# Copying the high halves of q and k from ScalarE's own DMA queue

### What is the reference?

```python
xn = layer_norm(x, norm_w, norm_b)
q = (xn @ q_w + q_b).reshape(Bx, Tx, H, -1)      # k and v alike
att = jnp.einsum('bnhl,bmhl->bnmh', q, k)
att = jax.nn.softmax(att + (1.0 - mask) * -1000000.0, axis=2)
y = jnp.einsum('bnmh,bmhl->bnhl', att, v).reshape(Bx, Tx, Dx)
e = jax.nn.silu(emb) @ emb_w + emb_b
scale, shift = jnp.split(e[:, None, :], 2, axis=2)
h = layer_norm(y, sb_norm_w, sb_norm_b) * (1.0 + scale) + shift
return x + jax.nn.silu(h) @ out_w + out_b
```

### Which lines change?

ACT itself issues the two copies of each high half, after a wait for its own evacuation; SyncE issues the one copy of the low half where it issued three. The counts on the stack semaphores stay as they were. The helper that numbers the evacuations moves up unchanged.

```diff
         STACK_DMAS = 2 * 3 + 1
+        HIGH_ROWS = {"q": (0, 2), "k": (0, 1)}
+        LOW_ROW = {"q": 1, "k": 2}
+
+        def stack_rows(n, row, g):
+            dst = {"q": q_stack, "k": k_stack}[n]
+            return dst[DH0 * row:DH0 * row + DH0, g, :, :].bitcast(F32)
...
-            def stack(n, g):
-                parts = {"q": (0, 1, 0), "k": (0, 0, 1)}[n]
-                dst = {"q": q_stack, "k": k_stack}[n]
-                for row, part in enumerate(parts):
-
-                    sp.dma_start(dst[DH0 * row:DH0 * row + DH0, g, :, :].bitcast(F32),
-                                 stage[n][:, part, :].bitcast(F32)).then_inc(stack_in[g], DMA)
+            def stack_low(n, g):
+                sp.dma_start(stack_rows(n, LOW_ROW[n], g), stage[n][:, 1, :].bitcast(F32)).then_inc(stack_in[g], DMA)
...
                     sp.wait_ge(work_read, use(b, g, "q", last)[1] + 1)
-                    stack("q", s_g)
+                    stack_low("q", s_g)
...
                     sp.wait_ge(work_read, use(b, g, "k", last)[1] + 1)
-                    stack("k", s_g)
+                    stack_low("k", s_g)
...
+            def stack_high(what, g, highs):
+
+                act.wait_ge(hi_done, highs)
+                for row in HIGH_ROWS[what]:
+                    act.dma_start(stack_rows(what, row, g), stage[what][:, 0, :].bitcast(F32)).then_inc(stack_in[g], DMA)
...
                             act.wait_ge(stack_in[p_g], DMA * STACK_DMAS * (p_b + 1))
                             static, number = use(b, g, what, last)
                             high_of(what, (g + 2) % NG, number, static)
+                            stack_high(what, (g + 2) % NG, high_count(b, g, "qk".index(what)))
```

More of the change, by code:

```diff
@@ L254, in step_of, with high_count @@
             return b * NG + g
+        HIGHS = 2 * NG + TT
+        def high_count(b, g, i):
+            return TT + 4 + HIGHS * b + (2 * g + (TT if g > 1 else 0)) + i + 1
         STACK_DMAS = 2 * 3 + 1
+        HIGH_ROWS = {"q": (0, 2), "k": (0, 1)}
[3 more added lines that the diff above has]
+            return dst[DH0 * row:DH0 * row + DH0, g, :, :].bitcast(F32)
         order = {n: dict(src=by_head, dst=as_by_head) if n in "qk" else {} for n in "qkv"}
@@ L348, in _ @@
                     sp.wait_ge(work_read, TT + 2 * g + i + 1)
-                    stack(n, g)
+                    stack_low(n, g)
             sp.wait_ge(film_full, 1)
@@ L767, in _ @@
                     n += 1
+                    stack_high(what, g, n)
             copy_film(0)
@@ L986, in finish_film @@
                     dve.tensor_tensor(film_b[i][:, :, :], film_b[i][:, :, :], film_c[:, i, :, :], ALU.add)
-            HIGHS = 2 * NG + TT
-            def high_count(b, g, i):
-                return TT + 4 + HIGHS * b + (2 * g + (TT if g > 1 else 0)) + i + 1
             def step(b, g, last=False):
```

### What does the profiler show before the change?

One profiled execution on the slowest core, in us unless ns is written; L12 is line 12 of the kernel. 1 busy time (PEld: TensorE's weight loads), 2 busy tenths in 40 slices (PEclk: granted clock), 3 DMA queues, 4 the chain that ended last, 5 costly groups with the idle time before them and its releaser, 6 DMA issues. The chain is left out here.

```text
span 3022.6 us, 43763 instructions
## 1 busy us (share of the span) xinstructions
PE 2785.9 (92%) x13890; PEld 1948.9 (64%) x13890; DVE 1914.1 (63%) x3292; ACT 1223.7 (40%) x2040; POOL 1338.6 (44%) x582
## 2 busy tenths in 40 slices
PE   6998899899889989988998968999999999999997
PEld 3555555555455555555555536888888888888886
DVE  5665665665566566556656546677777777677674
ACT  2444444444444444444444442333333333333332
POOL 0354545555554555555455532333333333333332
PEclk8999999999999999999999979999999999999999
DMA  7445545444554544455454440111111111111110
GB/s 214 93 68 89 88 70 86 77 82 74 88 88 69 87 78 82 75 88 88 69 87 64 69 140 32 47 46 46 46 46 46 46 46 46 46 46 46 46 31 28
DMA packets 114915, 211.44 MB, mean 70 GB/s; under 512 B 12408, under 2 KB 14508, under 8 KB 114876
## 3 DMA queue, kind: packets, MB, share of 16 engines
q1 hardware_dynamic: 114876, 210.94, 35.2%
HBM read 74.87 MB, written 34.18 MB: 36 GB/s over the span
## 5 line engine op out<-in xcount | busy, mean ns | idle before, releaser
L862 DVE TENSOR_REDUCE negmax<-max_bank 128x1 f32<-128x512 f32 x1024 | 682.2, 688 | 519.8 <-PE max_bank L497 519.6
L728 ACT ACTIVATE probs<-exp_bank 128x512 f32<-128x512 f32 x1024 | 598.7, 595 | 707.4 <-PE exp_bank L512 700.5
L271 POOL TENSOR_TENSOR probs_sum<-probs_sum,probs 128x2048 f32<-128x2048 f32 x126 | 577.2, 4581 | 224.7 <-ACT probs L728 222.8
L497 PE MATMUL max_bank<-k_stack,q_stack 98*128 98x512 f32 x1024 | 459.8, 453 | 127.0 <-DMA k_stack<-k_stage 87.5
L271 POOL TENSOR_TENSOR probs_sum<-probs 128x2048 f32<-128x2048 f32 x63 | 288.8, 4584 | 639.8 <-PE sums_bank L537 549.0
L497 PEld LDWEIGHTS max_bank<-k_stack,q_stack 98*128 98x128 f32 x1024 | 198.8, 196 | 426.7 <-issue 240.8
L512 PE MATMUL exp_bank<-q_stack,k_stack 100*128 100x512 f32 x1024 | 421.5, 423 | 23.7 <-ACT probs L728 23.5
L523 PE MATMUL y_bank<-probs,v_sb 128*32 128x512 f32 x2048 | 289.2, 638 | 0.7 <-ACT probs L728 0.7
L512 PEld LDWEIGHTS exp_bank<-q_stack,k_stack 100*128 100x128 f32 x1024 | 196.6, 195 | 109.2 <-ACT probs L728 71.8
L1489 POOL TENSOR_TENSOR sT_lo<-silu,sT_hi 128x512 fp32r<-128x512 f32 x128 | 172.9, 1371 | 176.0 <-DVE sT_hi L1604 176.0
L1270 PE MATMUL b_work<-ident,area 128*128 128x128 f32 x1536 | 192.8, 280 | 23.2 <-DVE area L1573 11.6
(11 more groups left out here) (203 smaller groups left out, 5326.4 us busy)
## 6 DMA issues: line engine op xcount, KB each, us to landing
q_stack<-q_stage SPq DMA_DIRECT2D x192, 256.0 KB
k_stack<-k_stage SPq DMA_DIRECT2D x192, 256.0 KB
x_sb<-in_x SPq DMA_DIRECT2D x16, 1024.0 KB, 5.3
yT_scratch<-y_stage SPq DMA_DIRECT2D x64, 256.0 KB
area<-yT_scratch SPq DMA_DIRECT2D x16, 1024.0 KB, 5.2
area<-in_x SPq DMA_DIRECT2D x64, 256.0 KB, 2.7
out_x<-result SPq DMA_DIRECT2D x64, 256.0 KB, 2.0
mask_bias<-mask_bias_scratch SPq DMA_DIRECT2D x16, 256.0 KB, 3.3
```

The costliest lines, as they stand in the source:

```text
L271: eng.tensor_tensor(probs_sum[:, :, :], so_far, probs[:, mt, :, :], ALU.add).then_inc(probs_added, 1)
L497: pe.matmul(max_bank[m % 2][:, :], q_stack[0:ROWS_MAX, g, j, nt * P:(nt + 1) * P], k_stack[0:ROWS_MAX, g, j, :], start=True, stop=True).th ...
L728: act.activation(probs[:, mt, j, :], exp_bank[k % 2][:, :], ACT.Exp).then_inc(exp_done, 1)
L862: dve.tensor_reduce(negmax[:, m:m + 1], max_bank[m % 2][:, :], AXX, ALU.max, negate=True).then_inc(max_done, 1)
```

### What were the times without the change?

| | before |
|---|---|
| median time | 3028.05 us |
| profiled execution: time / span | 3024.44 / 3022.6 us |
| TensorE busy | 2785.9 us (92%) |
| VectorE busy | 1914.1 us (63%) |
| ACT busy | 1223.7 us (40%) |
| GpSimd busy | 1338.6 us (44%) |
| hardware DMA queue, share of 16 engines | 35.2% of the span |
| granted TensorE clock, mean | 0.958 |

### Faster or slower?

Change in run time: -2.2%.

The kernel with the change takes 2959.61 us (median of 4 runs, 2957.52 to 2963.97) where the one before took 3027.56 us beside it: a ratio of 0.978, with a 95% interval of 0.9763 to 0.9797. That is 68 us less, inside the range of the prediction, and half as much again as its sum of 45 us.

A forecast was written before the change was run, and what follows sets the result against it. The prediction took TensorE to bound the attention part, held up once a step by copies. Shorter waits 43 us plus clock 10 less ACT's issues 8 gave 45 us saved: 2983 us, range 2945 to 3025.

The forecast's parts named there:

- its sum of 45 us: Whole kernel: 43 us from shorter waits plus 10 from the clock less 8 for ACT's issues.
- That TensorE is held up by the copies: First max-score matmul of the next head group: 33 waits in 64 steps, 87.5 us; earlier issue saves about 43 us.
- the last landing follows k's issues and moves by 1.4 us in every step: Copies into the stacks: two of three leave about 1.4 us earlier, and the whole train moves by about as much.
- one step: Step read for the forecast: k's high half ready at 683.54 us, low half at 685.03, TensorE going on at 695.41.
- The clock: TensorE in the attention part: shorter stalls should cost less time at the lower clock, perhaps 10 us.
- ACT's issues: Four issues a step on ACT, 2.5 us, delay exponentials; 0.25 us allowed in each of 31 steps without a wait, 8 us.
- The strongest way to a slower kernel: ACT's issues delay exponentials every step while saturated engines keep the landing in place: some 50 us slower, 3078 us; slower 0.13.

### Why was the prediction right in direction and short in size?

The main cause, shown: the copies start earlier, and above all those of q. With the early start on SyncE's queue alone, ACT issuing nothing, the kernel took 2962.0 us against 2959.6 with the change and 3027.0 before; with ACT's queue but the copies no earlier, 3016.7. With only q early it took 2973.7, with only k early 3015.2. TensorE's waits for the stacks fell from 87.5 us in 33 waits to 35.8 in 17.

All of the gain lies in the attention phase. It ended at 1769.4 us before and at 1702.4 after, and what follows it took 1253.2 and 1253.3 us. This is the phase before, then after (length; busy time of TensorE's matmuls, its weight loads, VectorE, ACT and GpSimd; granted clock, share of the DMA engines, GB/s):

```profile
0.00:1769.40 1769.40, 1583.50 (x7370) 922.42 (x7370) 1068.73 (x1684) 802.55 (x1377) 883.04 (x212) 0.94 0.50 85
...
0.00:1702.40 1702.40, 1563.70 (x7370) 913.55 (x7370) 1066.06 (x1684) 796.93 (x1377) 883.81 (x212) 0.96 0.51 88
```

So the 67.0 us are 47.2 us less idle time of TensorE (185.9 to 138.7) and 19.8 us less busy time for the same 7370 matmuls.

The Trainium skill, page "DMA: Bandwidth & Descriptors", section "Issuing engines are not separate DMA queues", says that transfers issued from several engines run on the same 16 DMA engines and that only the issuing time is saved. The trace agrees nearly: a second queue without an earlier start was worth about 10 us of 68.

Two steps of the four of each sequence matter here: the normalising step, in which VectorE also normalises the x of the next sequence, and the step behind it. Point by point:

- **That TensorE is held up by the copies, and that issuing sooner takes part of that away: right.** 51.7 us of waits went (87.5 - 35.8), where the prediction's sum had 43.
- **That the last landing follows k's issues and moves by 1.4 us in every step: wrong, and near the mark partly by luck.** It was read from one step, the one behind the normalising step, and from the wrong copies. The waits fell by 2.2 us each there (15 waits, 61.8 to 29.4 us) and by 1.2 us each in the normalising step (16 waits, 21.5 us in all, then one of 1.9). The six copies land 2.1 us apart in one train, q ahead of k, so two bounds hold. Where q sets the landing, as in both steps of the kernel before, the last landing was 15.5 to 16.5 us behind the first issue of q, over all eight kernels that were run. Where q has left early enough, as in the normalising step after the change, it was 8.1 to 8.2 us behind the first issue of k. In the step behind the normalising one the train that begins with q decided, before and after; the forecast of 1.4 us came near there because q moved by as much as k did (1.5 us; the landing went from 11.7 to 10.0 us behind the writing of k's high half). With only k early, 1.5 us sooner, half of the last copy's increments landed when they had before (9.4 to 9.5 against 9.6 us), and the last of them 1.0 us sooner (10.7).
- **What one step hid.** In the normalising step VectorE was busy with x, and the low half of q was ready 4.1 us behind the high one. There q's first copies left 3.7 us sooner in relation to k, the landing moved by 2.5 us (10.7 to 8.2), and nearly all of that step's waits went. Its period, from one evacuation of q to the next, fell by 2.0 us, that of the step behind it by 1.9; times 16 sequences that is 62 of the 68 us.
- **The store of y between q and k, which the prediction left out.** Its semaphore moved four times at its landing, where that of a stack moves 16 times for each copy, as many as the core has DMA engines; so it seems to use four of them. In the step behind the normalising one it landed, in the kernel before, 5.3 to 5.7 us behind the writing of k's high half, and four of the last copy's 16 increments came 1.8 us behind the rest (11.7 against 9.9). With only q early the store landed 1.6 us sooner (4.1), so did those four (10.1), and the other twelve only 0.3 us (9.6). In the normalising step after the change the store was in at 1.5 us, ahead of k's first copy (3.9), and no increment of a copy came more than 0.4 us behind its first. So the last landing in the step behind seems to hang on four engines that still have the store ahead of k. This is argued and not shown: the traces don't say which engine an increment comes from, no run left the store out, and with only k early the four came 0.6 to 1.0 us sooner though the store had not moved.
- **The clock, for which the sum had 10 us: half of what it was.** The granted clock in the stretch from 200 to 1600 us was 0.95 before and 0.97 after. In the attention phase the time at its lower level (1.2 GHz) fell from 201 to 123 us, and TensorE was busy for 158 and 116 us of it; TensorE's idle times ahead of it had become shorter. At half the clock these 42 us cost 21 us, and the busy time of the same matmuls did fall by 19.8 us. It is also why the gains don't add up: q early in the normalising step alone took 3010.2 us and everything else early 3009.5, each about 19 us less than before and both still at 0.95; the two together gave 68, not 38. In those two traces TensorE's idle time in the attention phase fell by 17.2 and 20.5 us, but its busy time rose by 4.3 and 6.1 us, where with both early it fell by 19.8. Why the clock stays up longer only with the early start in both steps was not tried in a run.
- **ACT's issues, for which the sum took off 8 us: too much.** ACT stood idle 1.35 us behind each pair of its issues (median), but TensorE's matmuls waited only 3.0 us more for exponentials (23.5 to 26.5 us, the lines below; 23.6 with SyncE issuing all copies early). TensorE's weight loads, which overlap its matmuls, waited longer for exponentials at the exponential scores (71.8 to 82.6 us) and shorter at y (30.9 to 5.6). The strongest way to a slower kernel was that these issues hold back the exponentials in every step, some 50 us on the wrong side; the delay on ACT is real, but little of it reached TensorE, and the landing did move.

```profile
PE exp_bank L512 <- ACT probs L728: 23.5, 50, 0.7
...
PE exp_bank L520 <- ACT probs L742: 26.5, 64, 0.7
```

Together, in the profiled executions: 51.7 us less waiting for the stacks, 3.0 us more for exponentials and 1.5 us more of other idle time make the 47.2 us; with the 19.8 us of busy time that is 67.0 us, against 68 in the medians.

### What carries over to other kernels?

When a consumer waits for a batch of copies, ask for each producer when its first copy could leave, in every kind of step, not only for the one that is issued last: a copy that waits for data it doesn't need delays the whole train behind it. To issue each piece when it is written brings this on one queue as well as on two. A mean share of the DMA engines that dips is not a gap: look at when the pieces land, and at what else was issued between them. To tell a shorter wait from a faster clock, compare TensorE's idle time and its busy time for the same matmuls.

### What did the runs show of the hardware?

- Copies of 256 KB within on-chip memory, queued one behind the other, landed 2.1 us apart (about 125 GB/s), on one queue or two.
- The store of y, also 256 KB, moved its semaphore four times at its landing, a copy of a stack 16 times. Behind the store, in the step after the normalising one of the kernel before, four of the 16 increments of each copy of k came 1.3 to 2 us after the other twelve.
- Earlier copies for k with q of the normalising step still late made that step longer: its period was 27.92 us (k alone early) and 28.29 (all else early), 27.58 before, and its landing came 11.5 and 11.6 us behind the writing of k's high half, 10.7 before. Behind the first issue of q the landing stayed where it was (16.3 and 15.8 us, 16.4 before).
- An issue cost ACT 0.6 us (1.21 for two), what it cost SyncE (1.88 for three). ACT stood idle 1.35 us (median of 64 pairs for q, and the same of 64 for k) between the writing of a high half and its next instruction, yet TensorE's matmuls waited only 3.0 us more for exponentials in the whole run.
